# Moving VectorE's output addition of the sixth step in among the rotary queries of the next group

## What was changed

VectorE's instructions are the same, in another order: in the seven groups that have a next one, the addition of the sixth step's output stands behind the second of the four query rotations and no longer behind the fourth. In the last group, which has no next one, the order is as it was. No other engine's program differs.

```diff
                 mix_lo(g, 6)
                 if more:
                     keys_rope(g + 1)
-                    for u in range(UB):
+                    for u in range(2):
                         queries_rope(g + 1, u)
                 x2_tile(g, 5)
+                if more:
+                    for u in range(2, UB):
+                        queries_rope(g + 1, u)
                 x2_tile(g, 6)
                 if more:
                     less_max(g + 1, 0)
```

## The computation

```python
h = x @ WA + bA
kv_lat, q_lat = jnp.split(h, 2, axis=-1)
kRt = _rope(h @ WB + bB, 0)
qRt = _rope(h @ WC + bC, 0)            # 16 heads x 64
q = q_lat @ WUQ; k = kv_lat @ WUK; v = kv_lat @ WUV      # 16 heads x 128
scores = einsum('bhqd,bhkd->bhqk', [q, qRt], [k, kRt]) * dk ** (-0.5)
attn = softmax(where(causal, scores, -inf))
out = einsum('bhqk,bhkd->bhqd', attn, v)
...
return out @ WZ + bZ                   # added to the block's input
```

## The kernel as it stood

| | |
|---|---|
| median of three runs | 1873.96 us |
| profiled execution | 1876.52 us, span 1874.7 us |
| PE busy (TensorE, matmul) | 1797.6 us, 96% |
| DVE busy (VectorE) | 925.5 us, 49% |
| ACT busy (ScalarE) | 630.2 us, 34% |
| POOL busy (GpSimd) | 702.7 us, 37% |
| PE idle before the first matmul of a part of `bank_o`, ended by VectorE's `x_res` addition | 16.5 us |

### Its profile

One profiled execution on the slowest core, in us unless ns is written; L12 is line 12 of the kernel. 1 busy time (PEld: TensorE's weight loads), 2 busy tenths in 40 slices (PEclk: granted clock), 3 DMA queues, 4 the chain that ended last, 5 costly groups with the idle time before them and its releaser, 6 DMA issues. The chain is left out here.

```text
span 1874.7 us, 29070 instructions
## 1 busy us (share of the span) xinstructions
PE 1797.6 (96%) x10656; PEld 1425.3 (76%) x10656; DVE 925.5 (49%) x1579; ACT 630.2 (34%) x1092; POOL 702.7 (37%) x526
## 2 busy tenths in 40 slices
PE   6799999999999999999999997999999999999997
PEld 4577777777777777777787776888888888888886
DVE  3565767566566656656423683242424233333332
ACT  4333333333333333333223112333333333333332
POOL 1231323123132312313000034565757575757564
PEclk9999999999999999999999998999999999999999
DMA  7000102010010102002123115033304230522011
GB/s 265 23 1 23 46 7 62 7 61 3 29 40 6 63 7 63 1 29 51 45 96 113 56 68 191 23 79 111 78 0 112 90 67 0 134 90 45 0 23 23
DMA packets 68795, 104.49 MB, mean 56 GB/s; under 512 B 12528, under 2 KB 29680, under 8 KB 68720
## 3 DMA queue, kind: packets, MB, share of 16 engines
q1 hardware_dynamic: 53568, 76.85, 12.3%
q0 software_dynamic: 7200, 16.78, 5.0%
q10 hardware_dynamic: 7952, 9.73, 1.4%
HBM read 78.18 MB, written 25.17 MB: 55 GB/s over the span
## 5 line engine op out<-in xcount | busy, mean ns | idle before, releaser
L1911 DVE CAST hh<-hid 128x512 fp32r<-128x512 f32 x128 | 95.5, 746 | 437.5 <-ACT hid L1838 437.5
L1754 POOL TENSOR_TENSOR w1l<-w_raw,w1h 128x512 fp32r<-128x512 f32 x112 | 185.0, 1652 | 146.7 <-ACT w1h L1830 146.6
L464 POOL TENSOR_TENSOR prob<-prob,rinv 128x512 f32<-128x512 f32 x64 | 66.7, 1043 | 436.2 <-DVE rinv L724 436.2
L97 PE MATMUL bank_o<-Mh,mix_h 128*128 128x512 f32 x512 | 210.2, 411 | 17.9 <-DVE x_res L731 16.5
L97 PE MATMUL e_h<-xh,w1h 128*128 (+1 forms) x512 | 201.0, 393 | 5.9 <-POOL w1l L1754 5.9
L99 PE MATMUL bank_o<-Mh,mix_l 128*128 128x512 f32 x512 | 203.6, 398 | 0.0
L98 PE MATMUL bank_o<-Ml,mix_h 128*128 128x512 f32 x512 | 203.5, 398 | 0.0
L97 PE MATMUL e_y<-w2h,hh 128*128 128x512 f32 x512 | 200.8, 392 | 1.5 <-DVE hl L1913 1.1
L98 PE MATMUL e_h<-xl,w1h 128*128 (+1 forms) x512 | 200.0, 391 | 0.0
L99 PE MATMUL e_h<-xh,w1l 128*128 (+1 forms) x512 | 200.0, 391 | 0.0
L99 PE MATMUL e_y<-w2h,hl 128*128 128x512 f32 x512 | 199.4, 389 | 0.0
(11 more groups left out here) (309 smaller groups left out, 3525.4 us busy)
## 6 DMA issues: line engine op xcount, KB each, us to landing
w_raw<-in_W_dram SPq DMA_DIRECT2D x56, 512.0 KB, 4.2
stage<-in_x_dram SPq DMA_DIRECT2D x8, 1024.0 KB, 6.0
x_res<-in_x_dram SPq DMA_DIRECT2D x32, 256.0 KB, 2.7
out_dram<-x_res SPq DMA_DIRECT2D x32, 256.0 KB, 2.0
flat_dram<-flat_sb ACTq DMA_DIRECT2D x32, 256.0 KB, 2.0
rows<-out_dram SPq DMA_DIRECT2D x4, 1024.0 KB, 5.3
stage<-in_W_dram SPq DMA_DIRECT2D x8, 512.0 KB, 5.2
x_res<-out_dram SPq DMA_DIRECT2D x3, 1024.0 KB, 5.1
```

What stands on the lines that cost most here:

```text
L97: nc.tensor.matmul(out, ah, bh, start=start and n == 0, stop=False)
L464: nc.gpsimd.tensor_tensor(prob[:, i % 2, :, :], prob[:, i % 2, :, :], rinv[:, :].unsqueeze(2).to_broadcast([P, HB, C]), ALU.mult).then_inc ...
L1754: nc.gpsimd.tensor_tensor(w1l[:, k, :, :], w1_at(pair, chunk), w1h[:, k, :, :].bitcast(F32), ALU.subtract).then_inc(S["w1_lo"], 1)
L1911: nc.vector.tensor_copy(hh[:, k, :], hid[:, k, :]).then_inc(S["h_hi"], 1)
```

## A guess before measuring

The prediction took TensorE to bound this stretch, working back to back except for one hole per group. It summed 1874.0 - 16.7 (holes) - 9 (clock drops) = 1848 us, with 1843 to 1858 us in 8 of 10 cases.

## On the chip

Run time went down by 1.4%.

The kernel after takes 1848.03 us (median of four runs, 1847.55 to 1848.77), the kernel before 1874.36 us (median of four, 1873.61 to 1876.39). The ratio is 0.9858 with a 95% interval of 0.9841 to 0.9875: 1.4% faster, 26.3 us. The profiled execution of the kernel after has a span of 1846.2 us where that of before has 1874.7; with 1876.52 us the latter is one of the longer executions of the kernel before, so the profiles differ by more than the medians.

What follows compares the result with a forecast made beforehand.

Steps and rivals of the forecast that it cites:

- The hole: TensorE's wait before the seventh product for VectorE's addition: 2.39 us in each of seven groups, 16.7 us, would go.
- The clock: Behind the holes, five to six drops of TensorE's granted clock to 0.50, caused by idling, would go: 8 to 10 us.
- The prediction's alternative: The clock drops come anyway, elsewhere in the kernel, and 1857 us remains; no separate chance given.
- The price: Third and fourth query rotation on VectorE come about 1.3 us later, with over 3 us of room before the scores.
- The strongest way to the other side: Late rotations delay the scores by 1.3 us net in each of seven groups, 1883 us; slower had chance 0.01.

## Review

### Why the prediction was right

The change made the kernel 26.3 us faster (1874.36 to 1848.03 us) because TensorE, which bounds the attention, no longer stands still for 2.23 us in seven of the eight groups. It had waited there for VectorE to empty the one output bank, an addition of 0.69 us that stood behind four rotations. In the profiled executions seven such holes were worth 16.7 us, and six falls of TensorE's granted clock to 0.50 that followed them 10.2 us. The prediction said 1848 us, out of these two terms, 16.7 and 9 us.

The hole: it was read as 2.39 us per group by the starts of the matmuls, 16.7 us in all, and was expected to close altogether, since the addition would end 2.1 us before TensorE wants the bank. It did: in the third group the addition ended at 383.04 us of the trace, TensorE took the bank up at 385.17, and its waits for that addition fell from 16.5 to 0.9 us.

The clock: the prediction held the granted clock of 0.50 behind the hole to be an effect of the idling and counted five to six falls at 1.67 us each, 8 to 10 us. Windows between 130 and 900 us, which is nearly all of the attention, show six before and none after, 10.2 us. The prediction's alternative, that the drops come anyway in another place and 1857 us remains, did not come about. That the idling brings them on is shown by the run that kept the old order and gave TensorE nine useless matmuls in the hole: it did more work, its clock stayed at 1.00, and it took 1863.62 us, a ratio of 0.9944 to the kernel before. The Trainium skill, in "TensorE: Matmul & The Clock Gate", section "What's actually happening", says that the clock is gated according to "how busy the PE has been recently", between 1.2 and 2.4 GHz. The rows of 0.50 and 1.00 agree with the two levels, and the falls behind the idling with the rest; but behind the second of the seven holes, as long as the others, the rows stay at 1.00.

The price: the third and fourth rotation were expected 1.3 us late, with over 3 us of room before the scores. The fourth came 0.7 us late, the room was 3.65 us (387.52 to 391.17), and TensorE did not wait for it. That it has an end was shown by putting the fourth rotation behind the next step's addition as well: TensorE then stood still for 2.49 us in each of seven groups and the kernel took 1875.89 us. The strongest way to the other side, late rotations that hold up the scores and 1883 us, was of this kind, and it takes a longer delay than the change makes.

That the median met the forecast within 0.1 us is luck, though the terms are not: executions of the kernel before differ by 2.8 us, the clock's term was 9 us and measured 10.2 in the profile, and the medians differ by 26.3 us where the profiled executions differ by 28.5.

The position counts from both sides. Behind the third rotation the addition ends just as the bank is wanted, and the kernel took 1850.3 us. Behind the first, VectorE waits 3.33 us for the sixth product with a rotation queued up behind it that ScalarE's copy needs, TensorE waits for that copy, and the kernel took 1873.47 us. An earlier addition as such brought nothing: where TensorE was not waiting, moving one ahead of a rotation left the time at 1848.97 us, beside 1847.83 us for the kernel after on the same chip.

Not settled: why the clock stayed up behind the second of the seven equal holes. Two holes that the change doesn't touch show the same: of eleven profiled executions, each with a hole of 2.23 us near 64 us and one of 1.89 us at the end of the attention, four have a fall behind the first and five one behind the second. So the idling brings the falls on here, as filling it shows, but it doesn't decide alone whether one comes. And 1 to 2 us between versions can't be assigned by order alone, since such single falls outside the changed stretch come and go between them.

### What to carry to other kernels

An instruction of an engine that is only half busy belongs where the bounding engine needs its result: set the time at which the result is wanted against the time at which its inputs are ready, and let it run between them, here between 388.98 and 391.83 us. Placed before its inputs are ready it blocks what is queued behind it: a wait of 0.61 us cost nothing here, one of 3.33 us as much as placing it too late (1873.47 us, 0.9985 of the kernel before). Count a hole of TensorE with what follows it: here seven holes of 2.39 us cost 16.7 us directly and 10.2 us more by the clock. After an engine's order is changed, look again at which additions or copies stand behind long groups: closing a hole of 0.35 us by moving a product opened one of 1.9 us elsewhere, and the kernel took 1865.75 us.

### What was not expected of the hardware

The clock fell behind six of seven holes of the same 2.2 us, behind five of seven of 2.15 us, behind six of seven of 2.49 us, and behind three of seven of 1.9 us; none followed a hole of 0.35 us. So useless matmuls in a hole can pay: nine of them per group made the old order 0.56% faster.

Filling a small hole gave back less than its length: with a product moved into the hole of 0.35 us of six groups, and the addition that this made late moved ahead, the attention was 1.2 us shorter than in the kernel after, though 2.3 us of such waits were gone. In the fourth group the stretch from the last scores' second part to the sixth query product took 4.98 us in the kernel after (406.76 to 411.74) and 4.76 with the product moved (407.29 to 412.05), 0.22 us less. TensorE's starts are 0.32 to 0.34 us apart where it passes between the mix and a product, and 0.23 us within one, and the reordering makes two such passages more per group, about 0.2 us: by these rows they are the missing part, though no run tried them by themselves.
